# First layer as one unrolled program: each batch's feed-forward between the state-space steps of the next batch

### What does this kernel compute?

```python
# layer 0, first half: state space (4 heads of 128, state 64), per batch
xn = _layernorm(x)
z, xBC, dt = split(xn @ W_in.T)             # 512, 640 and 4 columns
xBC = silu(conv4(xBC))                      # causal, per channel, with conv_w, conv_b
dt = softplus(dt + dt_bias)
y = _ssd(x_heads, dt, -exp(A_log), B, C) + D * x_heads    # scan along the 512 rows
y = rmsnorm(y) * silu(z)
x = x + _layernorm(y @ W_out.T)
# layer 0, second half: feed-forward, per row, 256 -> 1024 -> 256
h = silu(xn2 @ W1.T) * (xn2 @ W3.T)         # xn2 = _layernorm(x)
x = x + _layernorm(fwht(h) @ W2.T)
```

### Which lines change?

One block, with the feed-forward of batch b-1 inside the state-space cycle of batch b.

`ssm_block` and `ffn_block` become one block, `layer0_block`, without a loop. Each engine now has a `cycle(b)`: the steps of the state-space half of batch b, in between those of the feed-forward of batch b-1, in a fixed order. The feed-forward of the last batch stands behind the fourth cycle. The product of W2 and the Hadamard matrix is made in the chunks of batch 0. The eight PSUM banks are now shared by both halves: one gate bank and one up bank for the first three feed-forwards, one bank (CS) for the running sums where chunks took turns between two, and one (TURN) for the two kinds of transposes. So the second and later `chunk_front` wait for the exponentials of the chunk before. The 13 loads of attention constants move from the first block to the small block ahead of the memory weights, ahead of its three loads.

```diff
--- before.py
+++ after.py
...
+            for name in LOAD_MOE:
+                sp.dma_start(T[name][:], dram[name]).then_inc(T["s_moe"], 16)
...
-def ssm_block(nc, T, dram):
+def layer0_block(nc, T, dram):
...
+        F_GATE, F_UP, CS, BC, TURN, Y, ST, O = range(8)
...
+        half = sb("f_hidden", [P, HT // 2, S])
+        fly_s = fly[:].rearrange("p (j two) d -> p j (two d)", two=2)
+        hidden = [fly_s[:, j, :] if j < HT // 2 else half[:, j - HT // 2, :] for j in range(HT)]
...
+        def z_bank(t):
+            return (CS, BC, Y, ST)[t]
+        def conv_bank(j):
+            return (Y, ST, CS, BC, Y, ST)[j]
+        def gate_bank(f, j):
+            return F_GATE if f + 1 < B or j % 2 == 0 else 2
+        def up_bank(f, j):
+            return F_UP if f + 1 < B or j % 2 == 0 else 3
+        def out_bank(f, t):
+            return t % 2 if f + 1 < B else 4 + t
...
-            for name in LOAD_MOE:
-                sp.dma_start(T[name][:], dram[name]).then_inc(T["s_moe"], 16)
...
+            def cycle(b):
+                f, more = b - 1, b + 1 < B
+                steps_first(b)
+                if b:
+                    f_normed_rows(f)
+                steps(b)
+                convolve(b, 0, 1, 2)
+                hide(f, 0)
+                convolve(b, 3)
+                hide(f, 1)
+                convolve(b, 4)
+                hide(f, 2)
+                convolve(b, 5)
+                hide(f, 3, 4, 5)
+                chunk_sums(b, 0)
+                hide(f, 6, 7)
+                chunk_weights(b, 0)
+                chunk_sums(b, 1)
+                chunk_state(b, 0)
+                chunk_weights(b, 1)
+                chunk_sums(b, 2)
+                chunk_gate(b, 0)
+                if more:
+                    row_stats(b + 1)
+                chunk_state(b, 1)
+                chunk_weights(b, 2)
+                f_stats_out(f, 0)
+                chunk_gate(b, 1)
+                chunk_sums(b, 3)
+                f_out(f, 0)
+                chunk_stats(b, 0)
+                chunk_state(b, 2)
+                chunk_weights(b, 3)
+                chunk_out(b, 0)
+                f_stats_out(f, 1)
+                chunk_gate(b, 2)
+                f_out(f, 1)
+                chunk_stats(b, 1)
+                chunk_state(b, 3)
+                chunk_out(b, 1)
+                f_stats_out(f, 2)
+                chunk_gate(b, 3)
+                chunk_stats(b, 2)
+                f_out(f, 2)
+                chunk_out(b, 2)
+                f_stats_out(f, 3)
+                chunk_stats(b, 3)
+                f_out(f, 3)
+                chunk_out(b, 3)
+                f_row_stats(b)
...
+            for b in range(B):
+                cycle(b)
+            f_normed_rows(B - 1)
+            hide(B - 1, *range(HT))
+            for t in range(TPB):
+                f_stats_out(B - 1, t)
+                f_out(B - 1, t)
...
+            def f_pair(f, *js):
+                for j in js:
+                    if f < 0:
+                        continue
+                    hs = slice(j * P, (j + 1) * P)
+                    if j == 0:
+                        pe.wait_ge(f_xnT_ready, f + 1)
+                    elif f + 1 < B:
+                        pe.wait_ge(gate_ready, at(f, HT, j))
+                    elif j >= 2:
+                        pe.wait_ge(gate_ready, at(f, HT, j - 1))
+                    for k in range(KD):
+                        last = pe.matmul(bank[gate_bank(f, j)][:], w1[:, k, hs], f_xnT[:, k, :], start=k == 0,
+                                         stop=k == KD - 1)
+                    last.then_inc(gate_done, 1)
+                    if f + 1 < B and j:
+                        pe.wait_ge(hidden_ready, at(f, HT, j))
+                    elif j >= 2:
+                        pe.wait_ge(hidden_ready, at(f, HT, j - 1))
+                    for k in range(KD):
+                        last = pe.matmul(bank[up_bank(f, j)][:], w3[:, k, hs], f_xnT[:, k, :], start=k == 0,
+                                         stop=k == KD - 1)
+                    last.then_inc(up_done, 1)
+            def f_rows(f, t):
+                if t == 0:
+                    pe.wait_ge(hidden_ready, at(f, HT, HT))
+                    if f == 0:
+                        pe.wait_ge(w2h_ready, HT // 2)
+                elif t >= 2 and f + 1 < B:
+                    pe.wait_ge(f_x_ready, at(f, TPB, t - 1))
+                for j in range(HT):
+                    last = pe.matmul(bank[out_bank(f, t)][:, 0:D], hidden[j][:, t * P:(t + 1) * P], w2h[:, j, :],
+                                     start=j == 0, stop=j == HT - 1)
+                last.then_inc(f_o_done, 1)
...
+            def chunk_front(b, t):
+                cols = slice(t * P, (t + 1) * P)
+                if t == 0:
+                    pe.wait_ge(dA_ready, b + 1)
+                    pe.wait_ge(silu_ready, at(b, CJ, CJ))
+                elif t == 3:
+                    pe.wait_ge(yzT_ready, at(b, TPB, 1))
+                else:
+                    pe.wait_ge(xt_ready, at(b, TPB, t))
+                for h in range(NH0):
+                    last = pe.transpose(bank[TURN][:, h * P:(h + 1) * P], conv[:, h, cols], ident[:])
+                last.then_inc(xt_in_psum, 1)
+                if t == 0:
+                    pe.wait_ge(z_ready, at(b, TPB, 2))
+                else:
+                    pe.wait_ge(cb_ready, at(b, TPB, t))
+                pe.transpose(bank[BC][:, 0:DS], conv[0:DS, NH0, cols], ident[0:DS, 0:DS])
+                pe.matmul(bank[BC][:, P:2 * P], conv[0:DS, NH0, cols], conv[0:DS, NH0 + 1, cols], start=True,
+                          stop=True).then_inc(bc_in_psum, 1)
+                if t:
+                    pe.wait_ge(exp_ready, at(b, TPB, t))
+                for h in range(NH0):
+                    last = pe.matmul(bank[CS][:, h * P:(h + 1) * P], dA_rep[:, t * NH0 + h, :], tri[:],
+                                     start=True, stop=True)
+                last.then_inc(cs_done, 1)
...
+            def fill(b, t):
+                if b == 0:
+                    weights(t)
+                else:
+                    f_rows(b - 1, t)
+            def cycle(b):
+                f, more = b - 1, b + 1 < B
+                project_steps(b)
+                project_conv(b, 0, 1, 2)
+                if b:
+                    f_columns(f)
+                project_conv(b, 3, 4)
+                f_pair(f, 0)
+                project_conv(b, 5)
+                f_pair(f, 1)
+                project_z(b, 0, 1)
+                f_pair(f, 2)
+                project_z(b, 2, 3)
+                f_pair(f, 3, 4, 5)
+                chunk_front(b, 0)
+                f_pair(f, 6, 7)
+                chunk_front(b, 1)
+                chunk_scan(b, 0)
+                chunk_front(b, 2)
+                chunk_scan(b, 1)
+                chunk_columns(b, 0)
+                fill(b, 0)
+                chunk_front(b, 3)
+                chunk_out(b, 0)
+                chunk_scan(b, 2)
+                chunk_columns(b, 1)
+                fill(b, 1)
+                chunk_out(b, 1)
+                chunk_scan(b, 3)
+                chunk_columns(b, 2)
+                fill(b, 2)
+                chunk_out(b, 2)
+                chunk_columns(b, 3)
+                fill(b, 3)
                 if more:
                     columns(b + 1)
+                chunk_out(b, 3)
             columns(0)
             pe.wait_ge(T["s_ssm"], 16 * len(LOAD_SSM))
+            for b in range(B):
+                cycle(b)
+            pe.wait_ge(x_ready, at(B, TPB, 0))
+            f_columns(B - 1)
+            f_pair(B - 1, *range(HT))
+            for t in range(TPB):
+                f_rows(B - 1, t)
...
-        place(keep, ("vec", "ident", "tri") + LOAD_MOE)
+        place(keep, LOAD_SMALL)
...
-                done = ssm_block(nc, T, dram)
-            if upto >= 2:
-                ffn_block(nc, T)
-        place(keep, LOAD_EXP)
+                done = layer0_block(nc, T, dram)
...
```

More of the change, by code:

```diff
@@ L204, in row_stats @@
             def row_stats(b):
-                dve.wait_ge(T["s_x"] if isinstance(b, int) and b == 0 else T["s_xs"], 16)
+                dve.wait_ge(T["s_x"] if b == 0 else T["s_xs"], 16)
                 for t in range(TPB):
@@ L262, in steps_and_conv @@
                     last.then_inc(conv_ready, 1)
[L264 to L270, removed]
-                    dve.drain()
[L272 to L335, removed]
@@ new lines, in hide @@
+            def hide(f, *js):
+                for j in js:
+                    if f < 0:
+                        continue
+                    if f == 0 and j == 0:
+                        dve.wait_ge(had_done, HT // 2)
+                    dve.wait_ge(up_done, at(f, HT, j + 1))
+                    dve.wait_ge(gate_ready, at(f, HT, j + 1))
+                    dve.tensor_tensor(hidden[j], bank[up_bank(f, j)][:], act_gate[:, j % 2, :],
```

(203 more changed lines are left out.)

484 lines of the change are left out of this document (184 added, 300 removed).

### Where does the old version spend its time?

The page is one execution under the profiler, slowest core; times in us unless marked ns, Lnnn a source line. Parts: engine busy times, 40 slices in busy tenths (PEclk is TensorE's granted clock), DMA queues, the critical chain, the costliest instruction groups (busy, mean ns, idle before and its releaser), DMA issues. The chain is left out here.

```text
span 2011.6 us, 26422 instructions
## 1 busy us (share of the span) xinstructions
PE 1691.7 (84%) x7634; PEld 1179.1 (59%) x7634; DVE 1389.2 (69%) x3597; ACT 1170.3 (58%) x2846; POOL 611.4 (30%) x1916
## 2 busy tenths in 40 slices
PE   5878887888886688998899889988769999999987
PEld 2545454455564566786678667866635546455554
DVE  6565666322234899999999999999634465675646
ACT  3241433211122899999999999999617466363640
POOL 3424234100002445554554455444220110102000
PEclk9677788899988888998899889988989999999989
DMA  6000000000010000000000000000000000000000
GB/s 258 1 0 0 0 0 0 0 0 0 0 63 1 1 1 1 1 1 1 1 1 1 1 1 1 1 1 1 1 0 1 1 1 1 1 11 1 1 11 21
DMA packets 6851, 19.76 MB, mean 10 GB/s; under 512 B 960, under 2 KB 3904, under 8 KB 5440
## 3 DMA queue, kind: packets, MB, share of 16 engines
q1 hardware_dynamic: 6720, 18.23, 2.4%
HBM read 16.13 MB, written 2.10 MB: 9 GB/s over the span
## 5 line engine op out<-in xcount | busy, mean ns | idle before, releaser
L1282 ACT ACTIVATE mem_arena<-mem_arena,r_shift 128x256 f32<-128x256 f32 x864 | 385.1, 511 | 24.1 <-POOL r_shift L1221 24.0
L1052 DVE BATCH_NORM_STATS2 r_moments<-mem_arena 128x6 f32<-128x512 f32 x576 | 380.3, 691 | 10.6 <-ACT mem_arena L1282 7.8
L1361 PE MATMUL r_bank<-G,r_wT 128*128 128x256 f32 x1024 | 234.6, 389 | 3.9 <-ACT mem_arena L1282 3.7
L1361 PEld LDWEIGHTS r_bank<-G,r_wT 128*128 128x128 f32 x1024 | 197.3, 196 | 35.1 <-issue 8.6
L1377 PE MATMUL r_bank<-ident,mem_arena 128*128 128x128 f32 x576 | 111.6, 327 | 73.5 <-DVE mem_arena L1068 73.5
L1907 ACT ACTIVATE e_rows_p<-e_seen,e_NM 128x512 f32<-128x512 f32 (+3 forms) x256 | 134.3, 558 | 62.6 <-DVE e_NM L1599 62.6
L1029 DVE MAX8 r_top<-r_bank 128x8 f32<-128x256 f32 x384 | 145.8, 407 | 20.3 <-PE r_bank L1361 20.0
L1371 PE MATMUL r_bank<-G,ident 128*128 128x256 f32 x384 | 143.4, 461 | 10.5 <-ACT r_wT L1308 10.5
L1377 PEld LDWEIGHTS r_bank<-ident,mem_arena 128*128 128x128 f32 x576 | 80.6, 166 | 116.7 <-DVE mem_arena L1068 108.1
L1361 PE MATMUL r_bank<-G,r_xnT 128*128 128x256 f32 x512 | 122.1, 400 | 24.2 <-ACT mem_arena L1282 23.7
L1599 DVE CUSTOM_DVE_ANT_0 e_seen<-e_banks,mask_q 128x512 f32<-128x512 f32 (+3 forms) x256 | 110.3, 486 | 42.7 <-PE e_banks L2110 41.7
(11 more groups left out here) (292 smaller groups left out, 3366.5 us busy)
## 6 DMA issues: line engine op xcount, KB each, us to landing
w<-in_w SPq DMA_DIRECT2D x3, 1024.0 KB, 15.0
out_x<-X SPq DMA_DIRECT2D x4, 512.0 KB, 2.9
X<-in_x SPq DMA_DIRECT2D x1, 1536.0 KB, 11.1
w_in<-in_w_in SPq DMA_DIRECT2D x1, 1156.0 KB, 6.8
mem_arena<-in_wq SPq DMA_DIRECT2D x1, 1024.0 KB, 17.3
mem_arena<-in_wo SPq DMA_DIRECT2D x1, 1024.0 KB, 21.1
gate<-in_gate SPq DMA_DIRECT2D x1, 1024.0 KB, 4.7
up<-in_up SPq DMA_DIRECT2D x1, 1024.0 KB, 6.9
```

Source lines behind the costliest of these rows:

```text
L1052: last = dve.bn_stats(moments[:, a.lane, 2 * p:2 * p + 2, :].rearrange("p two c -> p (two c)"), u[a.lane][:, 2 * p:2 * p + 2, :].rearrange ...
L1282: last = act.activation(u[a.lane][:, h, :], u[a.lane][:, h, :] if k else scores[:, h, :], ACT.Relu, bias=shift[:, a.lane, h:h + 1])
L1361: last = pe.matmul(scores[:, h, :], lhs, (G1 if a.first else G2)[:, h, i, :], start=i == 0, stop=i == 1)
```

### What were the times without the change?

| | us |
|---|---|
| median of 3 executions | 2010.28 (2010.08 to 2017.34) |
| the profiled execution | 2013.53 |
| its span | 2011.6 |
| PE busy | 1691.7 (84%) |
| DVE busy | 1389.2 (69%) |
| ACT busy | 1170.3 (58%) |
| POOL busy | 611.4 (30%) |

### What was predicted before the run?

The prediction took hand-overs to bound the state-space chunks and TensorE the feed-forward. Three cycles at 118 instead of 137 us save 57, the 3 us terms cancel, loads cost 7: 50 us saved, 1960 us, between 1925 and 1988.

### Did it help?

Faster: a run takes 3.8% less time than it did.

The changed kernel takes 1929.83 us in the median of 4 executions (1928.26 to 1941.22), against 2010.66 for the kernel before (4 executions). The ratio is 0.9615, with a 95% interval from 0.9586 to 0.9645: 3.9% faster, 81 us. The profiled executions differ by 84.7 us in span (2011.6 and 1926.9).

The account below looks back on a forecast made before the run.

Parts of the forecast that it names:

- the length of the merged cycle: Layer 0, state-space half merged with the previous batch's feed-forward: 118 us a cycle against 137, so three cycles save 57 us.
- What a batch costs today: Layer 0 before the change: 87 us of state-space half plus 50 us of feed-forward, 137 us a batch.
- The hand-overs: State-space chunks: time goes in hand-overs between engines, some 52 of the 87 us a batch.
- The floor of a merged cycle: TensorE's work in a merged cycle: 67 us shrunk to about 55 by a higher clock, plus 45 of feed-forward, about 100.
- The projection part: State-space projections in a merged cycle: becomes about 50 us, full of matmuls.
- two terms of 3 us: Layer 0: Hadamard product and one meeting of engines save about 3 us; tighter banks in the first batch's chunks give 3 back.
- The loads: Ahead of the memory weights: 13 more transfers started at 0.48 us each, all engines waiting for the last, 7 us more.
- The way to end slower: Merged cycles: fixed order adds both halves' stalls, 140 us a cycle, loads still cost 7, total 2026 us; chance of slower 0.04.

### Why was the prediction right, and what it sized wrongly?

The change made the kernel 81 us faster, 2010.66 to 1929.83; the forecast was 1960, with a range of 1925 to 1988. The direction and the mechanism held. The gain was put at 50 us and is 81, mostly by one term, the length of the merged cycle: three cycles were to save 57 us and save 85.

**The main cause.** In the chunk parts of the state-space half (from a batch's first copy of Bt, the transposed B of the scan, to its last X tile) TensorE waited for the other engines and ran at a granted clock of 0.70 to 0.79. The change puts 20.7 us of feed-forward matmuls into each of three such chunk parts. The parts took 188 us in sum before and 196 after. So 62 us of TensorE work that stood behind them are done there for 8 us. Over the whole kernel, TensorE is idle for 51 us less and needs 34 us less for the same matmuls, together the 85 us between the two spans. That it is the overlap and not its wrapping is shown by the same new program with the feed-forwards left behind the state-space cycles, which took 2016.5 us (one execution), and by the old one with its loops written out, which took 2012.67 (ratio 1.0005, 0.9981 to 1.0029). Moving only the output products (41.4 us in all) behind their cycles took it to 1969.57, and the chunk parts stayed at 195 us without them.

**What a batch costs today: 137 us predicted, 134.5 measured.** The state-space half takes 255.8 / 3 = 85.3 us a batch from the second on. The feed-forwards of four batches take 203.8 us and the one that still stands alone 56.0, so three cost 147.8, 49.3 each.

**The hand-overs: some 52 of 87 us by the prediction, 13 by the trace.** The 52 us are the whole length of a chunk part by the prediction's cuts, not its hand-overs. In the first of the chunk parts compared here TensorE is busy for 52 of 65 us and waits for 12.8, so the chunks' time is mostly TensorE's own work at a low clock (0.70), with the hand-overs between it.

**The floor of a merged cycle: about 100 us predicted, 101.3 measured.** It came from TensorE's busy time (67 of its own and 45 of the feed-forward), with the 67 shrunk to 55 by a higher clock. That fewer pauses go with a higher clock was an estimate of the author from the clocks in the earlier trace rows, and the runs show it. From 116.46 to 204.30 us, a projection part and a chunk part of the kernel before, TensorE is idle for 17.1 us and the clock is 0.77. In the three merged cycles it is idle for 3.9, 4.3 and 6.3 us at a clock of 0.92, 0.95 and 0.95, a little below the 0.97 of the feed-forward that was expected. The three cycles' busy times are 104.5, 101.6 and 97.8 us. Taken off their mean of 101.3, eight pairs at 3.43 us, four output products at 3.45 and 1.1 us of transposes leave some 59 us of TensorE's own work, where the stretch before has 70.7. VectorE, put at 67 us, is busy for 67.1, 67.5 and 64.0. The clock in the projection parts is 1.00, in the chunk parts 0.87 to 0.92, where it was 0.95 to 0.98 and 0.70 to 0.79 before.

**The step that failed: the length of the cycle, 118 us predicted, 106.2 measured.** The prediction let the chunk part grow from 52 to 68 us, since a fixed order and shared banks would keep hand-overs and the 14 us of output products would be paid there for the most part. Measured with the cuts above, the chunk part grew by 2.6 us on average (7.7 / 3), while holding even more work, the products and two pairs of gate and up products. TensorE's idle time in a whole cycle is 4.9 us, where the prediction left 18 between its floor of 100 and its 118. Its mistake was to charge for matmuls in a stretch that has room for them: in the new program without the overlap TensorE is busy for 52.1 of the 62 us of such a stretch at a clock of 0.73, and with throwaway products in the places of the real ones its own work falls to about 38.5 us at a clock of 0.98 (the kernel took 2017.31 us with them and 2016.49 without). There were 10 us of pause and 13.6 us of clock to fill, room for 20.7 us. The prediction had the higher clock in its floor, but charged the chunk part 16 us more all the same, as if filler there paid nothing back in pauses and clock.

The granted clock of that first chunk part was 0.73 without filler and 0.98 with it. TensorE's own busy time fell by 13.6 us with the clock, and the part kept its length (62.05 and 62.10 us), since 20.7 us of products were added. Where nothing was added, a lower clock went with a longer part once: two chunk parts with the same instructions, in the kernel with its loops written out, took 60.22 us at a clock of 0.81 and 66.09 at 0.68. In the last batch's part it did not (59.4 us at 0.73 there, 59.7 at 0.79 in the kernel before). So the filler was nearly free here because it used up what the higher clock gave back, 13.6 us, and 7.0 us of pauses.

**The projection part: plus 15 us predicted, plus 18.3 measured.** This part, from the end of one chunk part to the start of the next, takes 40.8 us instead of 22.5, for six pairs (20.6 us) and the transposes. TensorE is busy for 39.4 of 40.7 us at a clock of 1.00 there, and work in it cost about its own price. Here the prediction was a little low.

**The rest of layer 0.** The first batch ends 4.9 us earlier than before (111.6 and 116.5 us). The prediction had two terms of 3 us cancel: 3 saved for the Hadamard product and one meeting of engines, 3 given back in the tighter banks.

The saving does not show. The product and the meeting stood ahead of the feed-forward, and from the last tile of the state-space half to the first gate product it took 8.5 us before and 8.0 after. In the new program without the overlap the four feed-forwards took 205.6 us without the product, and 203.8 before with it.

The tighter banks cost nothing that shows either: that same program has chunk parts of 62.1, 63.9 and 59.9 us, where the kernel before has 65.1, 63.6 and 59.7.

The first batch ends at 111.3 to 113.7 us in the six traces with the new program, which hold the Hadamard product as well, and at 116.0 and 116.5 in the two with the old one. That it ends earlier is shown, by 2.3 to 5.2 us; why is not.

**The loads: 7 us predicted, 6.4 measured.** The pause between the last tile of layer 0 and the memory weights went from 2.00 to 8.41 us, with 13 more starts at 0.475 us. Started inside the block behind, beside its work, they leave 2.00 us again, and the kernel takes 1923.31 us. That is 6.5 us less in the median, but the intervals of the two kernels overlap, so it is the pause that is shown and not the time of the kernel.

**The way to end slower**, a cycle of 140 us by stalls of a fixed order, did not come: TensorE's pauses in the first merged chunk part are 2.7 us in sum, where they were 12.8.

The sum: three cycles save 85.1 us (255.8 + 147.8 - 318.5), the first batch 4.9, the loads cost 6.4, together 83.6 of the 84.7 us between the two profiled spans; 1.1 us lies in the later stages, which ran the same program.

### What carries over to other kernels?

Where a stage is bound by hand-overs between engines, try independent matmuls in TensorE's pauses. Here they were nearly free up to the pauses plus what the higher clock gave back: 20.7 us of work in a part of 62 us with 10 us of idle time and a clock of 0.73, and the part kept its length. Work beyond that paid nearly its full price (a second set of products, 41.4 us, cost 37.9 us in the chunk parts, which had 2.6 to 5.4 us of idle time left), and the projection part, which the six pairs fill to 39.4 of 40.7 us, grew by 18.3 us for 20.6 us of pairs and the transposes. With the pauses filled, the lower clock cost its full time: the same merged chunk part took 63.45 us at a clock of 0.92 and 68.07 at 0.85, with 5.4 us of idle time in both. So cost each stretch by what bounds it, not with one margin for all; and start transfers inside a block that has other work (a pause of 2.00 us here), not in a block of their own that every engine must leave together (8.41 us).

### What did the runs show of the hardware?

In the second merged cycle, after pauses of 0.57 and 2.07 us, the scan's matmuls ran at a granted clock of 0.50. At the next chunk, with no further pause of TensorE in between, they ran at 1.00, and what had taken 0.79 us took 0.49. From the timeline and the windows of the changed kernel:

```profile
273.71 0.77 PE L853 MATMUL m_bank<-m_xd,m_W 128*128 128x128 f32 x2 [2.07 <-issue]
274.41 0.79 PE L854 MATMUL m_bank<-m_state,m_Ce 64*128 64x128 f32 x2
...
284.13 0.39 PE L853 MATMUL m_bank<-m_xd,m_W 128*128 128x128 f32 x2
284.44 0.49 PE L854 MATMUL m_bank<-m_state,m_Ce 64*128 64x128 f32 x2
```

```profile
273.71:281.37 7.66, 7.66 (x18) 4.25 (x19) 2.38 (x5) 1.93 (x5) 4.71 (x6) 0.50 0.00 0
284.13:288.36 4.23, 4.23 (x20) 2.45 (x18) 3.81 (x8) 1.21 (x3) 1.11 (x2) 1.00 0.00 0
```

Both stretches count as fully busy (7.66 of 7.66 us and 4.23 of 4.23), so a busy share alone hides this: it has to be read together with the clock. In a stretch with pauses the clock was worth 5.9 us between two chunk parts with the same instructions, in the kernel before with its loops written out: 60.22 us at 0.81 and 66.09 at 0.68, with 13.3 and 12.2 us of TensorE idle.

Nothing else was unexpected, except that the branches and register arithmetic of four engines' loops, gone in the kernel with its loops written out, cost nothing that could be measured (2012.67 us, ratio 1.0005, 0.9981 to 1.0029).
